# Column totals by adding transfers, four low halves on GpSimd, 14 walls in place of 17

### What is the reference?

```python
def reference(x, adj, L0_gnn_y):
    def _l2norm(v):
        n = jnp.sqrt(jnp.sum(v * v, axis=-1, keepdims=True))
        return v / jnp.maximum(n, 1e-8)
    def _L0_gnn_ref(x, y, adj):
        cos = _l2norm(x) @ _l2norm(y).T
        masked = cos + (1.0 - adj) * -1e10
        P = jax.nn.softmax(masked, axis=-1)
        return 0.5 * (P @ y) + 0.5 * x
    h = jnp.maximum(_layernorm(x, axis=-1), 0.0)
    return x + _L0_gnn_ref(h, L0_gnn_y, adj)
```

### What does the change do?

The eight additions of a batch of y to `y_fold` on GpSimd go. In their place the sync engine copies tiles 0 to 15 of y to `y_fold`, now 16 tiles wide, behind all loads, and GpSimd issues three transfers that add: tiles 16 to 31 of y onto it, its upper eight tiles onto the lower eight, then four onto four. The last two halvings stay on GpSimd. The low halves of the values of batches 3, 5, 6 and 7 move from VectorE (one instruction) to GpSimd (two). The walls are 14: 18, 20, 22, 24, 26, 28, 30 go and 19, 23, 27, 31 come. ScalarE makes the high halves at other steps.

```diff
@@ -48,7 +48,10 @@
 SCALE_GROUPS = ((0, 2), (2, 4)) + FLOOR_GROUPS[1:]
 HALF = BATCH // 2
 
-WALL_TILES = (6, 7, 8, 9, 10, 11, 12, 14, 15, 17, 18, 20, 22, 24, 26, 28, 30)
+WALL_TILES = (6, 7, 8, 9, 10, 11, 12, 14, 15, 17, 19, 23, 27, 31)
+POOL_V = (3, 5, 6, 7)
+V_HI_STEPS = {5: 1, 9: 2, 12: 3, 17: 4, 19: 5, 22: 6, 26: 7}
+V_LO_STEPS = {9: 2, 17: 4}
 WALL = 2.0 ** 36
 LAG = 1
 
@@ -105,6 +108,7 @@
         floored_y = sb("floored_y", [P, MT])
         unit_scale_y = sb("unit_scale_y", [P, MT])
         unit_y = sb("unit_y", [P, 2, BATCH, D])
+        scaled_y = sb("scaled_y", [P, BATCH, D])
         yt_hi = sb("yt_hi", [P, M], f16)
         yt_lo = sb("yt_lo", [P, M], f16)
         v = sb("v", [P, MT, VW], f16)
@@ -116,7 +120,7 @@
         y_rscale = sb("y_rscale", [P, 2])
         scale_ratio = sb("scale_ratio", [P, 1])
         out_scale = sb("out_scale", [P, 1])
-        y_fold = sb("y_fold", [P, BATCH, D])
+        y_fold = sb("y_fold", [P, MT // 2, D])
         y_total = sb("y_total", [P, ACC_W])
 
         w_hi = sb("w_hi", [P, W_SLOTS, ROWS], f16)
@@ -156,8 +160,10 @@
                                                            sem("y_scale_done"))
         y_rscale_done, out_scale_done = sem("y_rscale_done"), sem("out_scale_done")
         v_hi_done, v_ready = sem("v_hi_done"), sem("v_ready")
+        scaled_done, v_low_done = sem("scaled_done"), sem("v_low_done")
         ratio_done, summed_early, rescaled = sem("ratio_done"), sem("summed_early"), sem("rescaled")
         folded, total_done = sem("folded"), sem("total_done")
+        fold_copied, fold_added = sem("fold_copied"), sem("fold_added")
         total_spread, tiny_row_done = sem("total_spread"), sem("tiny_row_done")
         summed_late, tiny_added = sem("summed_late"), sem("tiny_added")
         scores_ready, exp_ready, masked = sem("scores_ready"), sem("exp_ready"), sem("masked")
@@ -207,6 +213,9 @@
             load_y(4)
             for k in range(6, MT // ADJ_STEPS):
                 load_adj(k)
+            for i in range(4):
+                sp.wait_ge(y_landed[i], 16)
+            sp.dma_start(y_fold[:], y_sb[:, 0:MT // 2, :]).then_inc(fold_copied, 16)
             sp.wait_ge(finished, 2)
             sp.dma_start(out[:, 2:4, :], result[:, 2:4, :]).then_inc(stored[1], 16)
             sp.wait_ge(finished, 3)
@@ -227,7 +236,6 @@
             pool.memset(ymax_diag[:, P:P + 1], Y_FLOOR / P).then_inc(consts_ready, 1)
             pool.memset(v[:, :, D:D + 1], 1.0).then_inc(consts_ready, 1)
             pool.memset(tiny[:], TINY).then_inc(consts_ready, 1)
-            pool.memset(y_fold[:], 0.0).then_inc(folded, 1)
             pool.memset(y_total[:, D:ACC_W], float(M // P)).then_inc(consts_ready, 1)
 
             def y_scales(group):
@@ -247,9 +255,29 @@
                                    unit_scale_y[:, t0:t1].unsqueeze(2).to_broadcast([P, t1 - t0, D]),
                                    ALU.mult).then_inc(y_unit_done, 1)
 
-            def fold(b):
-                pool.wait_ge(folded, b + 1)
-                pool.tensor_tensor(y_fold[:], y_fold[:], batch(y_sb, b), ALU.add).then_inc(folded, 1)
+            def v_low(b):
+
+                done = POOL_V.index(b)
+                pool.wait_ge(v_hi_done, b + 2)
+                if done > 0:
+                    pool.wait_ge(v_low_done, done)
+                pool.tensor_scalar(scaled_y[:], batch(y_sb, b), scale_of(b * BATCH), 0.0, ALU.mult,
+                                   ALU.add).then_inc(scaled_done, 1)
+                pool.wait_ge(scaled_done, done + 1)
+                pool.tensor_tensor(batch(v, b)[:, :, D + 1:VW], scaled_y[:], batch(v, b)[:, :, 0:D],
+                                   ALU.subtract).then_inc(v_low_done, 1)
+
+            def fold_second_half():
+
+                pool.wait_ge(fold_copied, 16)
+                pool.wait_ge(y_landed[4], 16)
+                pool.dma_start(y_fold[:], y_sb[:, MT // 2:MT, :], accum_op=ALU.add).then_inc(fold_added, 16)
+
+            def fold_dma(half, done):
+
+                pool.wait_ge(fold_added, 16 * done)
+                pool.dma_start(y_fold[:, 0:half, :], y_fold[:, half:2 * half, :],
+                               accum_op=ALU.add).then_inc(fold_added, 16)
 
             def absences(t):
                 i = WALL_TILES.index(t)
@@ -287,33 +315,30 @@
             to_unit(5)
             absences(14)
             absences(15)
-            fold(0)
+            v_low(3)
             absences(17)
-            fold(1)
+            absences(19)
+            scale(1)
             y_scales(6)
             to_unit(6)
-            absences(18)
-            scale(1)
-            absences(20)
-            fold(2)
             to_unit(7)
-            absences(22)
-            fold(3)
-            fold(4)
-            absences(24)
-            fold(5)
-            absences(26)
-            fold(6)
-            fold(7)
-            absences(28)
+            fold_second_half()
+            absences(23)
+            v_low(5)
+            fold_dma(8, 1)
+            v_low(6)
+            fold_dma(4, 2)
+            absences(27)
+            absences(31)
             pool.wait_ge(var_done, 1)
             pool.tensor_tensor(half_rstd[:], var4[:], neg_half[:, 0:NT], ALU.pow).then_inc(half_rstd_done, 1)
-            absences(30)
-
-            half, folds = BATCH, BATCHES + 1
+            v_low(7)
+            pool.wait_ge(fold_added, 48)
+            half, folds = BATCH, 0
             while half > 1:
                 half //= 2
-                pool.wait_ge(folded, folds)
+                if folds > 0:
+                    pool.wait_ge(folded, folds)
                 pool.tensor_tensor(y_fold[:, 0:half, :], y_fold[:, 0:half, :], y_fold[:, half:2 * half, :],
                                    ALU.add).then_inc(folded, 1)
                 folds += 1
@@ -418,10 +443,11 @@
                     deviations(NT - 2 + DEV_STEPS.index(s))
                 if s % BATCH == 0 and s // BATCH + 1 < BATCHES:
                     y_hi(s // BATCH + 1)
-                if s % BATCH == 1:
-                    if s - 1 == EARLY_TILES:
+                if s in V_HI_STEPS:
+                    b = V_HI_STEPS[s]
+                    if b * BATCH == EARLY_TILES:
                         act.wait_ge(y_scale_done, 2)
-                    v_hi(s - 1, s - 1 + BATCH)
+                    v_hi(b * BATCH, (b + 1) * BATCH)
             for t in range(MT - LAG, MT):
                 weights_hi(t)
             act.wait_ge(total_spread, 1)
@@ -585,8 +611,9 @@
                 b = s // BATCH + 1
                 if s % BATCH == 0 and b < BATCHES:
                     y_lo(b)
-                if s % BATCH == 1 and s > BATCH + 1:
-                    v_lo(s - 1, s - 1 + BATCH, s // BATCH + 2)
+                if s in V_LO_STEPS:
+                    b = V_LO_STEPS[s]
+                    v_lo(b * BATCH, (b + 1) * BATCH, b + 2)
                 if s == BATCH + 2:
                     v_lo(BATCH, 2 * BATCH, 3)
             for t in range(MT - LAG, MT):
@@ -656,8 +683,12 @@
                 pe.wait_ge(lo_ready, t + 1)
                 if t == 0:
                     pe.wait_ge(v_ready, 1)
-                elif t == 1 or t % BATCH == 0:
-                    pe.wait_ge(v_ready, t // BATCH + 2)
+                elif t == 1:
+                    pe.wait_ge(v_ready, 2)
+                elif t % BATCH == 0 and t // BATCH in POOL_V:
+                    pe.wait_ge(v_low_done, POOL_V.index(t // BATCH) + 1)
+                elif t % BATCH == 0:
+                    pe.wait_ge(v_ready, t // BATCH + 2 - len([b for b in POOL_V if b < t // BATCH]))
 
             def add_values(t, j):
```

### Where does the old version spend its time?

One profiled execution on the slowest core, in us unless ns is written; L12 is line 12 of the kernel. 1 busy time (PEld: TensorE's weight loads), 2 busy tenths in 40 slices (PEclk: granted clock), 3 DMA queues, 4 the chain that ended last, 5 costly groups with the idle time before them and its releaser, 6 DMA issues.

```text
span 67.5 us, 1625 instructions; the slowest of 8 cores (66.9 to 67.5 us)
## 1 busy us (share of the span) xinstructions
PE 57.7 (86%) x552; PEld 39.3 (58%) x552; DVE 55.8 (83%) x135; ACT 53.2 (79%) x137; POOL 47.8 (71%) x65
## 2 busy tenths in 40 slices
PE   0069979979999999999996999999999999999500
PEld 0023434526677777787763776877686667798400
DVE  0067689899998999989998599999989999997650
ACT  5119679997799999998679799499999999973100
POOL 5901966797849449999999999999999998000020
PEclk9999999999999999999999999999999999999996
DMA  0696899999999899999997300000000000000003
GB/s 0 230 244 108 149 193 315 352 394 352 403 374 253 253 309 355 340 333 345 352 318 294 143 0 0 0 10 0 0 0 0 0 0 10 0 0 0 0 22 138
DMA packets 3608, 11.11 MB, mean 165 GB/s; under 512 B 400, under 2 KB 656, under 8 KB 3600
## 3 DMA queue, kind: packets, MB, share of 16 engines
q1 hardware_dynamic: 3600, 11.01, 51.4%
HBM read 10.75 MB, written 0.26 MB: 163 GB/s over the span
## 4 chain that ended last, share of the span: by engine, by line
PE 50%; ACT 21%; DVE 14%; issue 5%; DMA 5%; DVEq 1%
PE sums L668 7%; PE sums L670 7%; PE sums L671 7%; PE scores L686 6%; PE scores L637 6%; ACT squares_y L339 6%; ACT scores L354 6%; PE scores L643 5%; PE scores L640 5%; DMA x_sb<-x 5%; ACT w_hi L365 4%; DVE scores L497 3%; DVE w_lo L504 3%; PE turned L679 3%; PE scores L647 3%
## 5 line engine op out<-in xcount | busy, mean ns | idle before, releaser
L668 PE MATMUL sums<-v,w_hi 128*128 128x129 f16 x128 | 23.4, 220 | 0.3 <-DVE sums L488 0.3
L670 PE MATMUL sums<-v,w_hi 128*128 128x128 f16 x128 | 23.5, 222 | 0.0
L671 PE MATMUL sums<-v,w_lo 128*128 128x129 f16 x128 | 23.4, 218 | 0.0
L504 DVE SCALAR_TENSOR_TENSOR w_lo<-scores,w_hi 128x512 f16<-128x512 f32 x32 | 21.9, 683 | 1.3 <-ACT w_hi L365 0.6
L365 ACT ACTIVATE w_hi<-scores 128x512 f16<-128x512 f32 x32 | 19.1, 598 | 1.4 <-DVE scores L497 1.3
L354 ACT ACTIVATE scores<-scores 128x512 f32<-128x512 f32 x32 | 19.2, 599 | 0.0
L668 PEld LDWEIGHTS sums<-v,w_hi 128*128 128x128 f16 x128 | 12.4, 96 | 3.1 <-issue 0.5
L670 PEld LDWEIGHTS sums<-v,w_hi 128*128 128x128 f16 x128 | 12.4, 97 | 2.7
L637 PE MATMUL scores<-xt_hi,yt_hi 128*128 128x512 f16 x32 | 12.2, 380 | 1.0 <-DVE w_lo L504 0.7
L671 PEld LDWEIGHTS sums<-v,w_lo 128*128 128x128 f16 x128 | 12.7, 99 | 0.0
L257 POOL TENSOR_SCALAR absent<-adj 128x512 bf16<-128x512 f32 x17 | 11.4, 679 | 1.6 <-DMA adj<-adj_t 1.5
(11 more groups left out here) (83 smaller groups left out, 77.9 us busy)
## 6 DMA issues: line engine op xcount, KB each, us to landing
adj<-adj_t SPq DMA_DIRECT2D x15, 512.0 KB, 16.9
y_sb<-y SPq DMA_DIRECT2D x3, 512.0 KB, 10.6
y_sb<-y SPq DMA_DIRECT2D x2, 256.0 KB, 4.5
adj<-adj_t SPq DMA_DIRECT2D x2, 256.0 KB, 9.3
x_sb<-x SPq DMA_DIRECT2D x1, 256.0 KB, 3.1
out<-result SPq DMA_DIRECT2D x2, 128.0 KB, 1.8
```

Of the source, the lines that this page charges most:

```text
L504: dve.scalar_tensor_tensor(w_lo[:, t % W_SLOTS, :], weights_of(t), PSCALE, w_hi[:, t % W_SLOTS, :], ALU.mult, ALU.subtract).then_inc(lo_re ...
L668: pe.matmul(bank[:, o:o + ACC_W], hi, high, start=(t == 0 and j % PER_BANK == 0), stop=False, skip_group_check=True)
L670: pe.matmul(bank[:, o:o + D], hi, low, start=False, stop=False, skip_group_check=True)
L671: return pe.matmul(bank[:, o:o + ACC_W], lo, high, start=False, stop=(t == MT - 1), skip_group_check=True)
```

### How long did it take before?

| what | value |
| --- | --- |
| time, median of 3 runs | 69.44 us (69.38 to 69.54) |
| profiled execution: its own time, its span | 69.23 us, 67.5 us |
| TensorE matmul busy | 57.7 us, 86% of the span |
| VectorE busy | 55.8 us, 83% |
| ScalarE busy | 53.2 us, 79% |
| GpSimd busy | 47.8 us, 71% |
| chain that ended last | TensorE 50%, ScalarE 21%, VectorE 14% |

### Did it help?

New time over old: 1.1005, so slower.

The changed kernel takes 76.44 us (median of 4 runs, 76.05 to 77.17) against 69.49 us for the kernel before in the same session: a ratio of 1.1005, with a 95% interval of 1.0907 to 1.1104. It is 7 us slower, outside the forecast range. The profiled execution took 76.05 us, its span is 74.3 us.

A forecast was written before the change was run, and what follows sets the result against it. TensorE was taken to bound the kernel from 36 us on. Gains of 0.65 + 0.69 = 1.3 us gave 68.1 us; a likeliest stall of 0.5 us made it 68.6 us, range 67.9 to 70.0.

The forecast's parts named there:

- TensorE bounds the kernel from 36 us on: Where the change acts, TensorE sets the time: busy 5.00 of 5.00 us from 40 to 45 us, DMA idle.
- Three walls fewer in that stretch, 0.65 us: Behind 36 us five walls remain against eight before, so TensorE's full stretch shrinks by 3 x 0.216 = 0.65 us.
- the wait at 36 us gone, 0.69 us: TensorE's 0.69 us wait at 36.03 us should vanish, as VectorE loses the low half at 33.63 us.
- Four low halves on GpSimd, 9 us: Each a scaling (about 1 us) and a subtraction (1.27 us), 9 us in all, so GpSimd's load hardly falls.
- The copy lands and the first adding transfer starts: The 1 MB copy starts near 38 us and takes 2.9 us at 368 GB/s; then come three adding transfers.
- GpSimd waits for each of three adding transfers before absences(23), (27) and (31): GpSimd stands in order behind three successive adding transfers of unknown speed, waiting for each before making these absences.
- Absences(27) ready near 52 us, a stall of 0.5 us: GpSimd has absences(27) ready near 52 us, about when TensorE wants it; likeliest stall 0.5 us, giving 68.6 us.
- The way to the other side, 70.2 us: Adding transfers at half the copy's rate or worse: absences(27) and total 2 to 3 us late, 70.2 us; slower 0.30.

The follow-up runs named there:

- the reordered kernel: The changed kernel with only GpSimd's list reordered: absences(27), (31) and low halves 5, 6 ahead of the second adding transfer, the third behind low half 7; 70.5 us.

### Why was the prediction wrong?

**The main cause.** GpSimd runs its list in order, and the change put the absences of tile 27 (the mask that TensorE adds to that tile's scores) behind a wait for two adding transfers, one after another. The first landed 8.7 us after its issue and the second 4.6 us. TensorE, which bounds the kernel there, stood 5.4 us for those absences, and its clock was then half for the next 3.9 us of work (4.9 to 5.9 and 2.3 to 5.7 us over the eight cores). With the same transfers and the same work, but those absences and two low halves ahead of the wait, the kernel took 70.5 us in place of 76.4; with the totals left out, 68.9. The kernel before took 69.7 us beside these two.

**TensorE bounds the kernel from 36 us on.** Right. Without the totals each core gained just what was taken off TensorE there. It is also why a wait of TensorE came through in full: it could not catch up.

**Three walls fewer in that stretch, 0.65 us, and the wait at 36 us gone, 0.69 us.** The mechanism was right and the second size off. Up to the scores of tile 27 the changed kernel's slowest core was 1.36 us faster than the slowest before. But the 0.69 us was read from one core, the slowest, and the wait was 0.2 to 0.7 us on the eight. Without the totals the cores gained 0.8 to 1.4 us in the middle, 1.0 on average, and the kernel 0.7 us (0.4 to 1.0) in place of the forecast 1.3.

**Four low halves on GpSimd, 9 us.** Somewhat too dear: the scaling took 0.69 to 1.0 us and the subtraction 1.12 us, about 8 us in all. GpSimd's busy time fell by 3.6 us. The low halves did no harm.

**The copy lands and the first adding transfer starts.** Right: a copy of 1 MB at 368 GB/s behind the last adjacency gives 41 us, and GpSimd issued the first adding transfer at 41.0 to 42.8 us.

**GpSimd waits for each of three adding transfers before absences(23), (27) and (31).** Misread from the change. Absences(23) stand behind the copy alone, (27) and (31) behind the first two adding transfers, and only the total waits for the third.

**Absences(27) ready near 52 us, a stall of 0.5 us.** This is the step that failed. It left about 11 us, from the copy's landing to 52, for two adding transfers whose speed no row showed, together with what stood around them. They took 8.7 and 4.6 us from issue to landing, with 0.3 us behind each, 0.6 us to issue the third transfer and 0.9 us for the absences themselves: counted from the first issue at 42.1 us, absences(27) were ready near 57.5 us. Two things make up the length. Adding moved 201 GB/s where a copy moved 386, so the bytes alone take 5.2 and 2.6 us by estimate; the other 5.5 us of the two landings lie outside the movement of the bytes. In the first transfer nearly 2 us passed between the last data and GpSimd's next step.

**The way to the other side, 70.2 us.** The mechanism was named in the right place, adding transfers at half the copy's rate and absences(27) behind them, and "slower" was given 30%. The range ended at 70.0 us, though, below this way's own 70.2. Its price was too low twice: the absences came 5.5 us late and not 2 to 3, and nothing stood in the sum for the clock. Holding TensorE busy through the wait, with 25 matmuls whose result nothing reads, brought 1.5 to 1.8 us back.

**What stays open.** The parts above add up to 5.4 + 1.8 - 1.0 = 6.2 us of the 6.95 us measured. From tile 5's scores to the last results the profiled runs took 48.5 to 49.0 us before and 54.2 to 55.9 after, 6.3 us more on the average core, so the parts account for that core. The rest lies with the slowest one: its start was 0.74 us late, and the lower clock lasted 6.8 us on five cores, with spans of 73.7 to 74.3 us, against 3.4 us on three, with 72.9 to 73.0. Why it lasts longer on some was not tested, nor whether the change has a part in the late starts. Nor was it tested why the 1 MB transfer lands nearly 2 us after its data has moved.

### What carries over to other kernels?

An instruction that waits for a transfer holds up everything behind it in its engine's list, so on an engine that feeds the bottleneck, put all whose inputs are ready ahead of the wait, and price a chain of dependent transfers by issue to landing of each, not by bytes over a rate: the first adding transfer took 8.7 us, three times the 2.9 us that its bytes over the copy's rate gave. When a forecast leans on a transfer of a kind that no row prices, let the range reach that far. A stall of TensorE of several microseconds was paid more than once here, as the work after it ran at the lower clock. And a wait read from one core's trace should be looked up on the others before it is counted as gain.

### What did the runs show of the hardware?

- An adding transfer within the on-chip memory kept the 16 DMA engines full at 201 GB/s, a plain one moved 386 GB/s. From issue to landing it was 7.2 to 8.8, 4.6 (up to 4.9 in the reordered kernel) and 3.3 us for 1, 0.5 and 0.25 MB, against 5.2 to 6.6, 3.0 and 2.4 us.
- Neither kind slowed TensorE or VectorE. With the absences ahead of the wait, from 50 to 55 us, beside the second adding transfer, TensorE was busy 4.95 to 5.00 of 5.00 us on the eight cores; beside the plain 1 MB copy, from 45 to 47 us, 2.00 of 2.00. VectorE's `w_lo` instruction took 683 ns before, 683 beside adding and 684 beside copying transfers.
- After 2.5 to 4.8 us without work, in a stall of 4.9 to 5.9 us, TensorE's granted clock went from 1.00 to 0.50. It stayed there for 6.8 us on five cores and 3.4 us on three, and came back 2.3 to 5.7 us after the work had begun again. With 25 idle matmuls in the gap it stayed at 1.00.
- Stalls of 2.3 to 2.7 us had two outcomes in one run: on three cores the clock was 0.50 for 3.4 us, from about 1 us after work had begun again, and on two it stayed at 1.00.
